# Orders of VectorE, GpSimd and ScalarE, and identity matmuls, around six waits of a two-layer graph transformer kernel

## What was changed

It reorders work at six places and adds `keep_warm` matmuls. First norm: GpSimd waits for both norm outputs before it splits `mix_v`. Degrees: GpSimd adds the bias rows before the lows of `mix_p`, and TensorE runs the high passes of `mix_p.0` before the transposes of the counts. Key features: the norm product of the keys has two columns per pair of heads instead of 128, and the key outputs come before the query inputs. Attention: the second value tile is behind the second pair of scores, sums are inverted before the copies, the transposes of the first sums come a pair later, and ScalarE's seventh quarter is rounded after the last exponential. Graph stage: `attT` is transposed behind `ffn_o`, `per_v` is loaded and split before `per_k`, whose lows follow the norm. Identity matmuls: 21 more around the first norm, the graph stage's norm and the second router.

```diff
-            "per_k", "per_v", "per_q", ...
+            "per_v", "per_k", "per_q", ...
...
+QUARTERS_BEHIND = [[0], [1], [2], [3], [4], [5], [], [6, 7]]
...
 # TensorE, attention
-                    if p == 0:
-                        behind_first_scores()
+                    if p == 1:
+                        behind_scores()
...
+                    if p == HP:
+                        spread_sums(0)
                     for h in pair_of(p - 1):
                         turn_probs(h)
-                    if p == HP - 1:
-                        spread_sums(0)
...
 # TensorE
-            to_features("xT0", XN, LN_IN0)
+            turn_tile("xT0", XN, LN_IN0, 0)
+            keep_warm(2)
+            turn_tile("xT0", XN, LN_IN0, 1)
+            keep_warm(3)
...
+            high_out(pe, "mix.oT.0")
+            projected_0 = take("mix_p.0")
+            with_high(projected_0, "mix_p", OT, 0)
             pe.wait_ge(acc_read, 1)
             turn_table("cntT", cnt)
-            for t in range(NT):
-                per_token("mix_p", OT, t, "mix.oT")
+            stored(pe, "mix.oT.0")
+            with_low(projected_0, "mix_p", OT, 0)
+            per_token("mix_p", OT, 1, "mix.oT")
...
-            pe.wait_ge(att_ready, 1)
-            turn_table("attT", att)
             per_token("ffn_v", XT, 0)
             attention("ffn", lambda: per_token("ffn_v", XT, 1))
             projected("ffn_o", "ffn")
...
+            pe.wait_ge(att_ready, 1)
+            turn_table("attT", att)
+            keep_warm(3)
             turn_tile("xT2", XN, LN_IN1, 0)
+            keep_warm(3)
...
-                        last = mm(ps[:, token(p)], lhs[:, p, token(t)], omega[:, 1, :] if job == "kf" else halves[:, :],
-                                  start=True, stop=True)
+                        if job == "kf":
+                            last = mm(ps[:, token(p)], lhs[:, p, token(t)], omega[:, 1, :], start=True, stop=True)
+                        else:
+                            last = mm(ps[:, 2 * p:2 * p + 2], lhs[:, p, token(t)], halves[:, 0:P:64], start=p == 0,
+                                      stop=p == HP - 1, skip_group_check=True)
...
-            keep_warm(8)
-            to_features("r1.xT", XN, LN_X3)
+            keep_warm(10)
+            turn_tile("r1.xT", XN, LN_X3, 0)
+            keep_warm(2)
+            turn_tile("r1.xT", XN, LN_X3, 1)
             keep_warm(4)
             router_hidden(1)
+            keep_warm(2)
             router_logits(1)
+            keep_warm(4)
             two_chunks("xT3", ZN, LN_Z)
...
 # VectorE, attention: maxima of a pair, then
-                    if p == 0:
-                        behind_first_scores()
+                    if p == 1:
+                        behind_scores()
+                    if p == HP - 1:
+                        invert_sums(0)
                     for h in pair_of(p - 1):
                         (copy of the transposed probabilities)
-                        if h in (3, H - 2):
-                            (inversion of the sums)
+                        if h == H - 2:
+                            invert_sums(1)
...
 # VectorE, features of L1_mix
-                v.tensor_scalar(PT[:, u, :], bank(n_job)[:, :], 1e-16, -0.5, ALU.max, ALU.mult)\
+                w = H if u < 2 else NT * N
+                v.tensor_scalar(PT[:, u, 0:w], bank(n_job)[:, 0:w], 1e-16, -0.5, ALU.max, ALU.mult)\
...
+            for t in range(NT):
+                exp_out(t, kphi_p[:, t, :])
             exp_in(2, "per.qf.0", "per.qn.0")
-            exp_out(0, kphi_p[:, 0, :])
-            exp_out(1, kphi_p[:, 1, :])
...
 # ScalarE
-                s.activation(PT[:, u, :], PT[:, u, :], ACT.Exp)
+                w = H if u < 2 else NT * N
+                s.activation(PT[:, u, 0:w], PT[:, u, 0:w], ACT.Exp)
...
-                    round_quarter(quarters[h])
+                    for n in QUARTERS_BEHIND[h]:
+                        round_quarter(quarters[n])
...
-            take_whole("attT", attT[:, :, :].rearrange("p t n -> p (t n)"))
...
-            attention("ffn", "per_k", "per_v")
+            attention("ffn", "per_v", "per_k")
+            take_whole("attT", attT[:, :, :].rearrange("p t n -> p (t n)"))
...
 # GpSimd
             rsqrt(LN_IN0)
+            pool.wait_ge(ln_out, 2 * LN_IN0 + 2)
             weight_low("mix_v")
...
-            pool.wait_ge(hots_plain, len(PLAIN_ORDER))
-            weight_low("mix_p")
             (bias rows added to X)
+            pool.wait_ge(hots_plain, 1)
+            weight_low("mix_p")
             pool.wait_ge(deg_ready, 1)
...
-            for w in ("ffn_k", "ffn_v", "ffn_o", "graph", "per_k", "per_v"):
+            for w in ("ffn_k", "ffn_v", "ffn_o", "graph", "per_v"):
                 weight_low(w)
             rsqrt(LN_IN1)
-            weight_low("per_q")
+            for w in ("per_k", "per_q"):
+                weight_low(w)
```

More of the change, by code:

```diff
@@ L61 @@
 WEIGHTS = (["mix_v", "mix_k", "mix_q", "gnn", "mix_p", "ffn_q", "ffn_k", "ffn_v", "ffn_o", "graph",
-            "per_k", "per_v", "per_q", "per_o", "sp_q", "sp_k", "sp_v", "tm_q", "tm_k", "tm_v",
+            "per_v", "per_k", "per_q", "per_o", "sp_q", "sp_k", "sp_v", "tm_q", "tm_k", "tm_v",
             "sp_o", "cr_q", "tm_o", "cr_k", "cr_v", "cr_o"]
@@ L109, in attention_jobs @@
     for p in range(HP + 2):
-        out += [f"{a}.s{h}" for h in pair_of(p)] + [f"{a}_v.1"][0:p == 0] + meanwhile(a, p)
-        out += [f"{a}.t{h}" for h in pair_of(p - 1)] + [f"{a}.r{p - HP + 1}"][0:HP - 1 <= p <= HP]
+        out += [f"{a}.s{h}" for h in pair_of(p)] + [f"{a}_v.1"][0:p == 1] + meanwhile(a, p) + [f"{a}.r0"][0:p == HP]
+        out += [f"{a}.t{h}" for h in pair_of(p - 1)] + [f"{a}.r1"][0:p == HP]
     return out
 JOBS = (["gateT"] + both("xT0", "mix_v", "mix_k", "mix_q", "gnn") + both("mix.kv")
-        + by_half("mix.num") + ["cnt.late"] + both("mix.oT") + ["cntT"] + both("mix_p", "adj")
-        + both("xT1") + ["r0.hid", "r0.out"] + both("ffn_q", "ffn_k") + ["attT", "ffn_v.0"]
+        + by_half("mix.num") + ["cnt.late"] + both("mix.oT") + ["mix_p.0", "cntT", "mix_p.1"] + both("adj")
+        + both("xT1") + ["r0.hid", "r0.out"] + both("ffn_q", "ffn_k") + ["ffn_v.0"]
         + attention_jobs("ffn") + both("ffn_o")
-        + ["xT2.0", "g.feat", "per_v.0", "xT2.1"] + both("per_k", "g.msg") + ["per_v.1", "g.hid"] + both("per_q")
+        + ["attT", "xT2.0", "g.feat", "per_v.0", "xT2.1"] + both("per_k", "g.msg") + ["per_v.1", "g.hid"] + both("per_q")
         + ["g.zT"] + both("per.kf", "per.kn", "per.qf", "per.qn")
@@ L823, in router_logits, with attention @@
                     .then_inc(full_of(f"r{n}.out"), 1)
-            def attention(name, behind_first_scores):
+            def attention(name, behind_scores):
                 a, causal = ATTENTIONS.index(name), name == "tm"
@@ L1304, in spatial_low, with attention, invert_sums @@
                     last.then_inc(read_of(job), 1)
-            def attention(name, behind_first_scores, behind_probs=lambda: None):
+            def attention(name, behind_scores, behind_probs=lambda: None):
                 a, causal = ATTENTIONS.index(name), name == "tm"
+                def invert_sums(j):
+                    hs = slice(4 * j, 4 * j + 4)
+                    stored(dve, f"{name}.s{4 * j + 3}")
+                    link(v.reciprocal(rprob[:, :, hs].rearrange("p t h -> p h t"), psum_[:, hs, :]))
+                    v.tensor_copy(spread(j).rearrange("p t (h n) -> p t h n", n=64),
+                                  rprob[:, :, hs].unsqueeze(3).broadcast_to([P, NT, 4, 64])).then_inc(sums_inverted, 1)
                 for p in range(HP + 1):
@@ L1577, in exp_out @@
                 dve.wait_ge(phi_exp, 4 + u + 1)
-                v.scalar_tensor_tensor(dst, PT[:, u, :], 1e-8, PR[:, u, :], ALU.max, ALU.mult).then_inc(phi_ready, 1)
+                if u < 2:
+                    ins = v.scalar_tensor_tensor(by_head(dst), PT[:, u, 0:H].unsqueeze(2).broadcast_to([P, H, 64]), 1e-8,
+                                                 by_head(PR[:, u, :]), ALU.max, ALU.mult)
+                else:
+                    ins = v.scalar_tensor_tensor(dst, PT[:, u, :], 1e-8, PR[:, u, :], ALU.max, ALU.mult)
+                ins.then_inc(phi_ready, 1)
             exp_in(0, "per.kf.0", "per.kn.0")
             exp_in(1, "per.kf.1", "per.kn.1")
+            for t in range(NT):
+                exp_out(t, kphi_p[:, t, :])
             exp_in(2, "per.qf.0", "per.qn.0")
-            exp_out(0, kphi_p[:, 0, :])
-            exp_out(1, kphi_p[:, 1, :])
             exp_in(3, "per.qf.1", "per.qn.1")
```

## What the kernel has to compute

```
x = x + L0_gnn(ln(x)) + L0_mix(ln(x))      # adjacency matmul; linear attention (elu + 1)
x = x + L0_ffn(ln(x))                      # router picks one of 3 softmax attentions, 8 heads
x = x + L1_gnn(ln(x)) + L1_mix(ln(x))      # edge softmax messages; Performer attention
x = x + cross(spatial(ln(x)), temporal(ln(x)))   # routed softmax attentions, then cross attention
x = x + gelu(ln(x) @ w1.T + b1) @ w2.T + b2

# L0_gnn: adj = min(counts of the edges both ways, 1) + eye; deg = sum(adj)
#         out = (adj * deg**-0.5 on both sides) @ (x @ W) + b
# L1_mix, features of queries and keys, per head of 64:
f = minimum(v @ omega, 50);  l2 = maximum(norm(v), 1e-8)
phi = maximum(exp(-0.5 * l2 * l2), 1e-8) * exp(f)
```

## The kernel as it stood

| | before |
|---|---|
| median of 3 runs | 353.4 us (353.17 to 354.09) |
| profiled execution, its own time | 355.16 us |
| span of the profile | 353.4 us |
| mean granted clock | 0.985 |
| TensorE busy | 324.3 us, 92% |
| TensorE weight loads | 274.7 us, 78% |
| VectorE busy | 232.8 us, 66% |
| ScalarE busy | 195.6 us, 55% |
| GpSimd busy | 196.0 us, 55% |
| DMA | 43.31 MB, mean 123 GB/s |

### One profiled run, no edit

How to read it: one execution, slowest core, us unless ns; L and a number is a source line. 1 busy time by engine, 2 the same in 40 slices (tenths; PEclk the granted TensorE clock), 3 DMA queues, 4 the chain that set the end, 5 groups by cost and what they waited for, 6 DMA issues and landing times. The chain is left out here.

```text
span 353.4 us, 6395 instructions
## 1 busy us (share of the span) xinstructions
PE 324.3 (92%) x2203; PEld 274.7 (78%) x2203; DVE 232.8 (66%) x429; ACT 195.6 (55%) x461; POOL 196.0 (55%) x172
## 2 busy tenths in 40 slices
PE   8799998898998799988878899999999989899996
PEld 7589876697765598975678778876899757799884
DVE  4999786646597612487598984528337697899800
ACT  3889779236894322256056896178455792566300
POOL 4797056126898420304224999378285991769910
PEclk9899999999999899999989999999999999999999
DMA  7970600049866250000008985326312562221000
GB/s 238 357 248 2 167 22 0 2 153 311 320 195 171 53 112 0 2 0 2 0 17 276 330 272 198 134 70 208 113 51 101 185 211 80 78 107 58 1 32 30
DMA packets 24402, 43.31 MB, mean 123 GB/s; under 512 B 3634, under 2 KB 3634, under 8 KB 24370
## 3 DMA queue, kind: packets, MB, share of 16 engines
q1 hardware_dynamic: 24082, 42.85, 37.6%
q10 hardware_dynamic: 288, 0.05, 0.1%
HBM read 42.37 MB, written 0.52 MB: 121 GB/s over the span
## 5 line engine op out<-in xcount | busy, mean ns | idle before, releaser
L1996 POOL TENSOR_TENSOR wl<-wraw,wh 128x512 fp32r<-128x512 f32 x123 | 166.5, 1354 | 72.8 <-ACT wh L1707 49.9
L1707 ACT CAST wh<-wraw 128x512 fp32r<-128x512 f32 (+1 forms) x136 | 78.5, 623 | 16.7 <-DMA wraw<-in_ffn_w 5.2
L577 PE MATMUL bank<-XT,wh 128*128 128x256 f32 x208 | 51.9, 288 | 3.2 <-POOL wl L1996 2.1
L577 PE MATMUL bank<-XT,wl 128*128 128x256 f32 x208 | 51.0, 283 | 0.0
L577 PEld LDWEIGHTS bank<-XT,wh 128*128 128x128 f32 x208 | 39.7, 191 | 5.1 <-POOL wl L1996 2.5
L577 PEld LDWEIGHTS bank<-XT,wl 128*128 128x128 f32 x208 | 39.8, 191 | 0.0
L1986 POOL TENSOR_TENSOR rstd<-ve,half 128x1 f32<-128x1 f32 x14 | 8.5, 605 | 49.6 <-DVE ve L1149 49.5
L1770 ACT ACTIVATE PR<-bank,nmax 128x256 f32<-128x256 f32 (+1 forms) x64 | 29.2, 467 | 6.5 <-DVE nmax L1318 3.4
L584 PE MATMUL bank<-XT,wh 128*128 128x256 f32 x208 | 28.7, 283 | 0.0
L1325 DVE COPY PT<-bank 128x512 f32<-128x512 f32 (+1 forms) x32 | 19.8, 646 | 13.3 <-PE bank L869 13.3
L584 PEld LDWEIGHTS bank<-XT,wh 128*128 128x128 f32 x208 | 26.6, 192 | 0.0
(11 more groups left out here) (303 smaller groups left out, 729.9 us busy)
## 6 DMA issues: line engine op xcount, KB each, us to landing
wraw<-in_weights SPq DMA_DIRECT2D x88, 256.0 KB, 3.8
wraw<-in_sp_w SPq DMA_DIRECT2D x22, 256.0 KB, 4.4
wraw<-in_ffn_w SPq DMA_DIRECT2D x20, 256.0 KB, 6.3
wraw<-in_tm_w SPq DMA_DIRECT2D x16, 256.0 KB, 6.0
rslot<-in_rows SPq DMA_DIRECT2D x9, 256.0 KB, 5.5
X<-in_x SPq DMA_DIRECT2D x2, 256.0 KB, 3.2
router_w<-in_routers SPq DMA_DIRECT2D x1, 512.0 KB
out<-ZN SPq DMA_DIRECT2D x2, 256.0 KB, 2.0
```

Of the source, the lines that this page charges most:

```text
L577: mm(ps[:, f * N:(f + 1) * N], part[:, token(2 * (j % 2) + f)], src[0][:, c, :], start=begin, stop=False, skip_group_check=True)
L1707: s.copy(parts(k)[0], raw(k, choice)).then_inc(high_done, 1)
L1996: g.tensor_tensor(lo, raw(k, choice), hi.bitcast(F32), ALU.subtract).then_inc(low_done[0], 1)
```

## A guess before measuring

TensorE was taken to bound the kernel, busy 324.3 of 353.4 us. Gains of 1.5 + 1.1 + 1.3 + 2.0 + 1.8 + 0.8 = 8.5 us, less about 1.0 in new waits, gave 345.9 us, range 342.5 to 349.8.

## Timing with the edit

New time over old: 0.9861, so faster.

| | before | after |
|---|---|---|
| median | 353.75 us (353.17 to 355.84, 4 runs) | 349.68 us (347.94 to 351.41, 4 runs) |
| ratio to before | | 0.9861, 95% interval 0.9824 to 0.9898 |
| profiled execution, its own time | 355.16 us | 347.94 us |
| span of the profile | 353.4 us | 346.1 us |
| mean granted clock in the profile | 0.985 | 1.00 |

The kernel is faster by 4.1 us. The changed kernel, run again in a later series, took 349.14 us against 354.65 (ratio 0.9831, 0.9767 to 0.9895), 5.5 us less. So the traces say where time went, and medians say how much.

The account below looks back on a forecast made before the run.

Parts of the forecast that it names:

- Key features, 1.3 us: Second layer's key features: norm passes of two tiles shrink from 512 to 8 columns, key outputs come first; 1.3 us gained.
- Graph stage, 1.8 us: Graph stage: the 0.6 us wait for the heads' lows goes; with most of the clock loss, 1.8 us gained.
- Attention, 2.0 us: Attentions: earlier maxima and a skipped ScalarE weight quarter remove about half of the 4.1 us waited for probabilities, 2.0 us.
- The clock, 1.7 us for each stretch at 0.83: Three 10 us stretches behind norm or router waits each lose 1.7 us; added identity matmuls fill those waits.
- First norm, 1.5 us: First norm: its second apply no longer runs beside a GpSimd weight low; 1.5 of 2.75 us credited, weights still arriving.
- Degrees, 1.1 us: Degrees: dinv no longer waits behind the bias adds; 1.1 us gained.
- 1.0 us back for per_k's low parts: About 1.0 us of the gain returns as new waits, mostly for per_k's lows, which now follow the norm.
- The rival: 21 identity matmuls outrun their waits, clock still falls, about 2 us gained elsewhere: 356 us; chance of slower 0.03.

## Review

### Why the prediction was right in direction and range, and where its sizes were off

The forecast was 345.9 us, 7.5 us less than before, in a range of 342.5 to 349.8. It came out 4.1 us less in one series and 5.5 in another. 349.7 us is inside the range by 0.1 us only, and by some luck: terms that were too high (the attention, the clock, the first norm) and terms that were too low (the degrees) partly made up for each other.

The main cause of the gain is the reorders. With them alone, without one added identity matmul, the kernel took 349.6 us against 354.0; with all of the change it took 349.7 and 349.1. Which of them carries how much is shown for one alone: with the key features as before the kernel was 1.15 us slower (350.3 against 349.1, ranges apart). With the graph stage's order as before it was 2.5 us slower by medians (351.6 against 349.1), but by 1.2 between the fastest runs, and in its trace 2.8 of 3.4 us were lost ahead of the stage, to weights that came late and a clock that fell; an estimate from these is about 1 us. For the degrees, no run undoes the change, but every trace that has it shows a lead of 1.4 to 1.9 us at the first add behind them.

Point by point:

- *Key features, 1.3 us.* Right: with the norm product over 512 columns and the key outputs behind a query input again, TensorE waited 1.32 us there, and the kernel was 1.15 us slower. ScalarE's exponential of the norms fell from 128x512 to 128x8 elements, 0.63 to 0.21 us, and the key outputs no longer queue behind the query inputs.
- *Graph stage, 1.8 us: the 0.6 us waited for the heads' low parts, and most of the clock.* With four quarters less for GpSimd, VectorE wrote the two low parts in 1.46 us, not 3.16, and the wait is gone; the lead grew by 0.9 us from the attention's last products to ffn_o. With the former order the low parts took 2.38 us and the wait was about 0.1 us, so this run does not show that the wait hangs on the order. Moving attT's transposes out of the busy stretch was not priced; they and the waits around them took 0.75 us before and 0.35 with the former order. The clock gave 1.7 us in the trace of the matmuls alone. Whether 1.8 us was the right size is open.
- *Attention, 2.0 us.* This step failed: "about half of the 4.1 waited for probabilities goes". With the former order back, the kernel took 348.5 us, not a microsecond or two more. TensorE's waits for ScalarE's exponentials were 3.9 us in one place in the old order, 1.9 and 1.8 us in two places in the new. ScalarE was busy 9.8 of 10 us in the middle of the first attention in either order, so maxima that are ready earlier start next to nothing sooner, and TensorE then meets the bank of the next scores before ScalarE has read it.
- *The clock, 1.7 us for each stretch at 0.83.* This failed too: it was priced stretch by stretch as if TensorE bounded each. With the matmuls alone all three were at full clock and the kernel was 1.2 us faster, not 5.1. In the trace only the one behind the first attention paid its 1.7 us; the first paid 0.3, and at the router 0.8 us were won and lost again before the first scores, with 0.94 us of waiting for a low part of a weight. An execution of the reorders without the matmuls shows the same at another place: its clock fell behind the first router, which cost 1.43 us against the changed kernel, and 0.11 us of that was left at the first attention, since the changed kernel had waited for weights meanwhile. The forecast did discount the other two, but not enough. On top of the reorders no gain of the matmuls can be measured in the medians, though the traces show 1.5 us for them behind the first attention, and about 1 us may hide in the intervals, which reach 1.3 us to either side. The Trainium skill, "TensorE: Matmul & The Clock Gate", in the section "Why this matters for your kernels", advises against idle gaps between bursts of matmuls. The traces agree that filling them holds the clock, here with waits of 0.7 to 1.6 us (1.4 and 0.7 at the first norm, 1.6 and 0.8 behind the first attention); the time says that holding it pays only where TensorE is what the stage waits for.
- *First norm, 1.5 us.* This step failed as well, though what it said of the norm came true: the output fell from 1.59 to 0.55 us, TensorE's waits of 1.4 and 0.7 us there are gone, and TensorE was 1.58 us ahead when the first layer's keys met its values. But moving GpSimd's bias adds earlier put them beside VectorE's writing of Q, which went from 1.28 to 3.07 us, and one job later the lead was 0.66 us. (No run tried the bias adds by themselves.) At the end of the counts TensorE was 0.5 us ahead and VectorE 0.1 us behind. The forecast saw GpSimd slow VectorE at the norm and did not ask beside what the moved adds would run.
- *Degrees, 1.1 us.* Right and undersized: from there to the products of the scaled adjacency the lead grew to 1.9 us, so this stage gave 1.4 to 2.1. Besides the 1.1 us waited for dinv, 0.7 us waited for the counts before their transposes went, since the high passes of mix_p now fill it. The forecast did not price that.
- *1.0 us back for per_k's low parts.* Not seen: the profile of the changed kernel lists no wait of TensorE from 118 to 145 us. New waits came elsewhere, 0.75 us for the keys by values and 1.8 us for the scores.
- *The base.* The forecast summed waits of one execution that ran 1.4 us above its kernel's median. The profiled executions of before and after differ by 7.3 us, close to the forecast, where the medians differ by 4.1. A sum that matches the difference of two single traces is not thereby confirmed.
- *The rival*, identity matmuls that run past the ends of their waits: not seen. With them alone the kernel was faster, and across the router, where ten of them are new, the lead grew from 6.8 to 7.6 us with them and from 6.2 to 6.7 without.

Open: how much of the first stretch the bias adds cost, how much the graph stage's order carries beyond the estimate, and whether the former attention order is faster than the new one (348.5 against 349.1 and 349.7, with overlapping ranges).

### What to carry to other kernels

Price a low-clock stretch by what its stage waits for, not by the clock: the same 0.83 over 10 us was worth 1.7 us where TensorE set the pace and next to nothing where TensorE would have waited for weights anyway. When a wait on one engine is to shrink, find out whether its releaser was idle or busy; if busy, as ScalarE in these attentions, giving it its input earlier moves the wait to the next job. Work moved on GpSimd needs a free stretch of VectorE as well as one of its own, as the slower writing of Q beside the bias adds suggests. One undo per part on the chip is worth more than a sum of waits over two traces, but compare its trace first up to the place that was undone: here a run 2.5 us slower had lost most of that before it.

### What the runs showed of the hardware

GpSimd and VectorE slowed each other more unevenly than expected. Eight bf16 comparisons of 128x256 took 1.66 us alone and 3.70 us beside GpSimd's subtractions; two fp32 instructions of 128x512 with two SBUF inputs took 1.28 and 3.07 us. The Trainium skill, "SBUF — State Buffer", in the section "SBUF: two separate sides", says that the two share one port pair as an exclusive lock, for VectorE's two-port modes and for those with two SBUF inputs. The traces agree in that both kinds of instruction were held up; that the loser waits for a whole instruction isn't resolved by them.

The clock can fall in one execution and stay up in another that had just done the same: between 68 and 72 us it averaged 0.57 in the trace of the reorders alone and 1.00 in that of the whole change, with the same work and the same three waits of 0.33 to 0.37 us ahead of it. The two programs differ only in identity matmuls elsewhere.

The scatter of a kernel's runs is only in part that of its clock. The changed kernel took 347.9 and 349.2 us at a mean granted clock of 1.00, 350.2 at 0.994 and 351.4 at 0.990, and with the former order of the graph stage it took 349.95 us at 1.00 and 351.3 to 352.1 at 0.995 to 0.989. But runs of the kernel before took 352.7 us at 0.985 and 354.7 at 0.990, and without the added matmuls the changed kernel took 350.17 us at 1.00 and 348.99 at 0.99.
